# First attention: projections in pieces between the first maxima's products, q and k blocks turned by fp32r products

## What was changed

The projections of tiles 5, 6 and 7 are cut into chunks that stand between the first group's products, and so do two turned stacks and, after the last four products, one product with zeros each. The bias goes into the projection as two fp32r products with a high and a low part. The stacks are turned by an ordinary fp32r product with an identity instead of an fp32 transpose. There are 10 products with zeros at the start where there were 12. The identity's load goes from SyncE's queue to ScalarE's, VectorE's clearing of the second and third k buffer is spread between the copies, and ScalarE copies tile 4 before the first k strips. Declarations of buffers and semaphores are left out of the diff.

```diff
-            sp.dma_start(ident[:], eye).then_inc(got["eye"], 16)
...
-            def project0(t):
-                if t == 0:
-                    pe.wait_ge(got["wqkv"], 16)
-                    pe.wait_ge(got["bqkv"], 16)
-                    pe.wait_ge(pool_init, 1)
...
-                for c in range(KC):
-                    nc.tensor.matmul(bank[bank0(t)][:, 0:192], xT0[:, c, t * P:(t + 1) * P], w_qkv[:, c, :],
-                                     start=(c == 0), stop=False)
-                nc.tensor.matmul(bank[bank0(t)][:, 0:192], ones_row[:], b_qkv[:], start=False, stop=True)\
-                    .then_inc(pe_qkv0, 1)
+            def project0(t, chunks=range(KC)):
+                if chunks[0] == 0:
+                    if t == 0:
+                        pe.wait_ge(got["wqkv"], 16)
+                    if t <= TB or t == TB + 2:
+                        pe.wait_ge(got_xT[t if t <= TB else TB + 1], 16)
+                    if t in (2, 3):
+                        pe.wait_ge(dve_qkv0, t - 1)
+                to = bank[bank0(t)][:, 0:192]
+                for c in chunks:
+                    nc.tensor.matmul(to, xT0[:, c, t * P:(t + 1) * P], w_qkv[:, c, :], start=(c == 0), stop=False)
+                if chunks[-1] == KC - 1:
+                    if t == 0:
+                        pe.wait_ge(dve_bias, 1)
+                        pe.wait_ge(pool_init, 1)
+                    nc.tensor.matmul(to, ones_row[:], bias_hi[:], start=False, stop=False)
+                    nc.tensor.matmul(to, ones_row[:], bias_lo[:], start=False, stop=True).then_inc(pe_qkv0, 1)
+
+            def stay_warm(products):
+
+                for _ in range(products):
+                    nc.tensor.matmul(bank[6], zeros[:, 0:P], zeros[:], start=True, stop=True)
...
             def transpose_heads(to, rows, g):
                 for t in range(TB):
-                    mm = nc.tensor.transpose(bank[to][:, t * P:(t + 1) * P],
-                                             rows[:, t, 4 * g:4 * g + 4, :].rearrange("p h e -> p (h e)").bitcast(F32), ident[:])
+                    mm = nc.tensor.matmul(bank[to][:, t * P:(t + 1) * P],
+                                          rows[:, t, 4 * g:4 * g + 4, :].rearrange("p h e -> p (h e)"), unit[:],
+                                          start=True, stop=True)
...
-            for _ in range(12):
+            for _ in range(10):
                 nc.tensor.matmul(bank[2], zeros[:, 0:P], zeros[:], start=True, stop=True)
-            for t in range(6):
+            for t in range(5):
                 project0(t)
             transpose_stack(0)
             transpose_stack(1)
-            project0(6)
-            scores_for_max(0, range(2))
-            project0(7)
-            for m in range(2, 16):
-                scores_for_max(0, range(m, m + 1))
-                if m in (3, 5):
-                    transpose_stack((m + 1) // 2)
+            project0(5, (0, 1))
+            for m in range(16):
+                scores_for_max(0, (m,))
+                if m < 2:
+                    project0(5, (2 + m,))
+                elif m < 10:
+                    project0(6 + (m - 2) // 4, ((m - 2) % 4,))
+                elif m in (10, 11):
+                    transpose_stack(m - 8)
+                elif WARM:
+                    if m == 12:
+                        pe.wait_ge(act_qkv1, 3)
+                    stay_warm(WARM)
...
+            act.dma_start(ident[:], eye).then_inc(got["eye"], 16)
             stack_q0()
+            evacuate_qkv1(TB)
             evacuate_stack(0)
-            for t in range(TB, TILES):
+            for t in range(TB + 1, TILES):
                 evacuate_qkv1(t)
...
-            for group in range(3):
-                nc.vector.memset(KM[group][:].bitcast(F32), 0.0).then_inc(dve_zero, 1)
-            for t in range(TB):
-                evacuate_qkv(t)
+            nc.vector.memset(KM[0][:].bitcast(F32), 0.0).then_inc(dve_zero, 1)
+            dve.wait_ge(got["bqkv"], 16)
+            step(nc.vector.tensor_copy(bias_hi[:], b_qkv[:]))
+            tt(bias_lo[:], b_qkv[:], bias_hi[:].bitcast(F32), ALU.subtract).then_inc(dve_bias, 1)
+            nc.vector.memset(KM[1][:].bitcast(F32), 0.0).then_inc(dve_zero, 1)
+            evacuate_qkv(0)
+            nc.vector.memset(KM[2][:, 0:2].bitcast(F32), 0.0)
+            evacuate_qkv(1)
+            nc.vector.memset(KM[2][:, 2:4].bitcast(F32), 0.0).then_inc(dve_zero, 1)
+            dve.wait_ge(got["eye"], 16)
+            nc.vector.tensor_copy(unit[:], ident[:]).then_inc(dve_unit, 1)
+            evacuate_qkv(2)
+            evacuate_qkv(3)
             stack0()
```

More of the change, by code:

```diff
@@ L42 @@
 STACKS_ON_VECTOR = (1,)
+WARM = 1
 STACK_STEP = {(0, 0): 4, (1, 0): 5, (2, 0): 6, (3, 0): 7}
@@ L128, in build @@
         b_qkv = sb("b_qkv", [1, 192], F32, s0)
-        ones_row = sb("ones_row", [1, P], F32, s0)
+        unit = sb("unit", [P, P], F32R, s0)
+        bias_hi = sb("bias_hi", [1, 192], F32R, s0)
+        bias_lo = sb("bias_lo", [1, 192], F32R, s0)
+        ones_row = sb("ones_row", [1, P], F32R, s0)
         qkv = sb("qkv", [P, B, 3, TB, HD0], F32, s0)
@@ L203, in build @@
         act_T = sem("act_T")
-        act_K, dve_zero = sem("act_K"), sem("dve_zero")
+        act_K, dve_zero, dve_bias = sem("act_K"), sem("dve_zero"), sem("dve_bias")
+        dve_unit = sem("dve_unit")
         act_W = sem("act_W")
@@ L396, in _ @@
             ms(half[:], -0.5)
-            ms(ones_row[:], 1.0)
+            ms(ones_row[:].bitcast(F32), 1.0)
             for b in range(B):
@@ L528, in transpose_stack @@
                     pe.wait_ge(got["eye"], 16)
+                    pe.wait_ge(dve_unit, 1)
                 if n < 2:
```

## The computation

```
qk = (x @ Wqk_w.T + Wqk_b)              # 128 columns: 8 heads of 8, q and k interleaved
v  = (x @ Wv_w.T + Wv_b)                # 64 columns
scores = einsum(q, k)                   # 8 heads per sequence, 512 x 512 each
attn = softmax(scores) / 8.0
out = einsum(attn, v) @ Wo_w.T + Wo_b
x = layernorm(x + out)
x = layernorm(x + ffn0(x)); x = layernorm(x + attn1(x)); x = layernorm(x + ffn1(x))
```

## Where the time went without the edit

| | before |
|---|---|
| median of 3 runs | 581.49 us (581.46 to 582.3) |
| profiled execution | 581.52 us, span 579.3 us |
| PE busy | 554.2 us (96%) |
| DVE busy | 313.5 us (54%) |
| ACT busy | 200.6 us (35%) |
| POOL busy | 329.2 us (57%) |
| mean granted TensorE clock | 0.98 |

### One profiled run, no edit

One profiled execution on the slowest core, in us unless ns is written; L12 is line 12 of the kernel. 1 busy time (PEld: TensorE's weight loads), 2 busy tenths in 40 slices (PEclk: granted clock), 3 DMA queues, 4 the chain that ended last, 5 costly groups with the idle time before them and its releaser, 6 DMA issues.

```text
span 579.3 us, 9053 instructions
## 1 busy us (share of the span) xinstructions
PE 554.2 (96%) x3574; PEld 438.1 (76%) x3574; DVE 313.5 (54%) x458; ACT 200.6 (35%) x342; POOL 329.2 (57%) x324
## 2 busy tenths in 40 slices
PE   9999989999999999999999997999996889999996
PEld 5665655788888888888888885888885678888884
DVE  4576657473465354221005678898997455544065
ACT  0437756232222222220000104786887343333000
POOL 2265601007798657657589785446655358977511
PEclk9969999999999999999999998999997999999998
DMA  8211100003544532111123222322221013222112
GB/s 299 84 36 39 55 19 2 0 1 114 197 144 134 194 125 66 50 50 54 56 54 102 62 92 63 94 64 57 58 70 43 1 36 92 91 75 73 53 54 91
DMA packets 24699, 44.12 MB, mean 76 GB/s; under 512 B 2513, under 2 KB 5842, under 8 KB 24658
## 3 DMA queue, kind: packets, MB, share of 16 engines
q1 hardware_dynamic: 20144, 34.50, 20.2%
q10 hardware_dynamic: 4514, 9.05, 4.4%
HBM read 37.25 MB, written 2.10 MB: 68 GB/s over the span
## 4 chain that ended last, share of the span: by engine, by line
PE 68%; issue 13%; POOL 12%; ACT 4%; DVE 3%; POOLq 0%; DVEq 0%; ACTq 0%
PE banks L494 20%; PE banks L496 19%; PE banks L498 14%; PE banks L595 3%; PE banks L575 3%; PE banks L553 2%; POOL z L371 2%; PE banks L512 2%; POOL ring L483 2%; POOL vs L378 2%; DVE smax L1127 2%; POOL cT L369 2%; POOL rstd L353 2%; POOL ring L479 1%; ACT vbd L1036 1%
## 5 line engine op out<-in xcount | busy, mean ns | idle before, releaser
L494 PE MATMUL banks<-xh,ring 128*128 128x512 f32 x400 | 159.1, 398 | 3.8 <-issue 3.4
L496 PE MATMUL banks<-xl,ring 128*128 128x512 f32 x400 | 157.3, 393 | 0.0
L483 POOL TENSOR_TENSOR ring<-raw,ring 128x512 fp32r<-128x512 f32 x75 | 100.2, 1336 | 5.9
L494 PEld LDWEIGHTS banks<-xh,ring 128*128 128x128 f32 x400 | 76.1, 190 | 20.5 <-issue 4.0
L496 PEld LDWEIGHTS banks<-xl,ring 128*128 128x128 f32 x400 | 76.1, 190 | 16.2 <-issue 0.5
L498 PE MATMUL banks<-xh,ring 128*128 128x512 f32 x224 | 87.2, 389 | 0.0
L479 POOL TENSOR_TENSOR ring<-raw,uscale 128x512 fp32r<-128x512 f32 x42 | 44.6, 1062 | 72.9 <-PE banks L498 50.5
L494 PE MATMUL banks<-ring,hid 128*128 128x512 f32 x184 | 71.8, 390 | 0.0
L498 PE MATMUL banks<-ring,hid 128*128 128x512 f32 x184 | 71.6, 389 | 0.0
L963 ACT CAST hid<-hf 128x512 fp32r<-128x512 f32 x46 | 28.5, 621 | 112.4 <-DVE hf L1218 75.2
L353 POOL TENSOR_TENSOR rstd<-mv,half 128x1 f32<-128x1 f32 x32 | 19.3, 604 | 80.3 <-DVE mv L1194 79.4
(11 more groups left out here) (128 smaller groups left out, 915.9 us busy)
## 6 DMA issues: line engine op xcount, KB each, us to landing
raw<-units SPq DMA_DIRECT2D x87, 256.0 KB, 2.7
scan<-units ACTq DMA_DIRECT2D x8, 1024.0 KB, 5.7
kbd<-kT SPq DMA_DIRECT2D x32, 128.0 KB, 2.4
x_tok<-x SPq DMA_DIRECT2D x1, 2048.0 KB, 10.0
out<-x_tok SPq DMA_DIRECT2D x8, 256.0 KB, 2.0
xT<-xT SPq DMA_DIRECT2D x4, 256.0 KB, 4.5
xT<-xT SPq DMA_DIRECT2D x2, 512.0 KB, 6.6
bias<-b SPq DMA_DIRECT2D x1, 768.0 KB, 4.4
```

Of the source, the lines that this page charges most:

```text
L483: nc.gpsimd.tensor_tensor(lo, w, hi.bitcast(F32), ALU.subtract).then_inc(w_ready, 1)
L494: nc.tensor.matmul(psum, sh, mh, start=first, stop=False)
L496: mm = nc.tensor.matmul(psum, sh, ml, start=False, stop=last and sl is None)
```

## Timing with the edit

Change in run time: -1.2%.

The changed kernel takes 575.31 us (median of 4 runs, 571.64 to 576.73), the kernel before 581.82 us (4 runs, 581.46 to 582.3). The ratio is 0.988, with an interval of 0.9844 to 0.9916: 6.5 us faster. The profiled execution took 575.31 us, with a span of 573.3 us against 579.3.

What follows compares the result with a forecast made beforehand. TensorE and VectorE by turns were taken to bound the path up to the second exponential, TensorE behind it. Terms of 4.4, 0.4, 0.5 and 2.7 us summed to 8.0 us, so 573.5 us, range 571.0 to 576.8 us.

Steps and rivals of the forecast that it cites:

- last terms: First attention, if TensorE holds 2.4 GHz: last six reductions no longer late, 0.5 us; work before the second exponential, 2.7 us.
- The way to no gain that the prediction named: First group's maxima: clock falls earlier, turns take about 18 us instead of 13.3, giving back 4.4 us; near 582 us.
- half-way case: First attention: the clock is lost only behind the maxima, for a total of about 577 us.
- The head, up to the first maximum's product: Kernel start: the first maximum's product starts near 16.5 us instead of 20.95 us, 4.4 us earlier.
- two first products with zeros fewer: Kernel start: two warming products dropped give 0.9 us, 5.19 / 12 each, if the inputs have landed.
- The other terms of the head: Before the first maximum's product: tile 5's projection leaves, 2.0 us; tile 6's, about 1.0 us exposed; biases perhaps 0.5 us.
- The two fp32r bias products: Projections before the first maximum's product: biases as two fp32r products perhaps save 0.5 us.
- The maxima: First group's reductions: 0.4 us net from a wait removed against longer turns, plus 0.5 us from reductions no longer late.
- The wait of 1.2 us before the third reduction: First group's maxima: this wait goes, against turns growing from 0.65 to perhaps 0.70 us; net 0.4 us.
- From the last reduction to the second exponential: Turning and score products before the second exponential take about half at 2.4 GHz: 2.7 us.
- Turning by fp32r products: Turns by fp32r products instead of fp32 transposes: counted as free.
- the last term: Turning and score products before the second exponential, at 40.31 us, take about half at full clock: 2.7 us.

## Looking back

### Why the prediction was right, and where its terms were off

The prediction was 573.5 us, in 571.0 to 576.8; measured were 575.31 us. Its mechanism, an earlier start of the first maxima and a clock that no longer falls, is what the traces show, and the main cause is these two together. They were separated by undoing one at a time, in one profile for each kernel. The stretch compared runs from the start of the second tile's projection to the feed-forward's first product, since what lies before it varies from run to run by when TensorE reaches full speed. In this stretch the changed kernel is 6.26 us shorter than the kernel before (89.17 us against 95.43). With the projections alone back in their old places 2.45 us of that was lost, with the clock at 1.00. With the four products with zeros behind the last maxima products alone left out 2.30 us was lost, with the clock at 0.50 from about 29.5 to 36.3 us. With both undone 5.40 us was lost and the kernel took as long as before (ratio 0.9996, 0.998 to 1.0012).

*The step that was not argued right: what holds the clock.* The prediction's last terms (0.5 us for reductions that are no longer late, 2.7 us behind the maxima) stand under the condition that TensorE stays busy enough for 2.4 GHz. The only work that it put into the turns (one maximum's product and what stands behind it) were the chunks of projection; it did not speak of the four products with zeros. The chunks alone do not do it. With the turns filled by chunks, and without the four products, the clock still went to 1.2 GHz; with those four products and the old, mostly empty turns it stayed at 2.4 GHz. The way to no gain that the prediction named, a clock that falls all the same and earlier, did not come. Its half-way case, a clock lost only behind the maxima and about 577 us, is what the kernel without the four products shows: 578.46 us, outside the range. So the forecast came out by four products that its working does not name, and that part of it is luck.

*The head, up to the first maximum's product: 4.4 us forecast, 3.56 us measured.* The sum had 0.9 us for two first products with zeros fewer. In the profile of the changed kernel they gave 0.09 us (the second tile's projection at 7.94 us instead of 8.03): the first projection began 0.79 us earlier, but eight of its products took 2.28 us instead of 1.46. Its weight loads show half speed there. In the changed kernel (columns: shortest, median and longest ns, first and last start):

```profile
L516 PEld LDWEIGHTS banks<-w_qkv,xT x8: 190/337/337, 4.9 to 7.1; 128*128 128x128 f32 x8
```

and in the kernel before:

```profile
L512 PEld LDWEIGHTS banks<-w_qkv,xT x8: 190/190/331, 5.8 to 7.1; 128*128 128x128 f32 x8
```

Over the eight profiles of these kernels, ten first products against twelve put the second tile 1.1 us earlier, so the term was about right on the mean and this one run had little of it. The other terms of the head hold: tile 5's projection left it (2.01 us), and between the first turned stack and the first product 1.89 us pass instead of 2.84. The two fp32r bias products save 0.12 us for each tile (a tile takes 1.89 us instead of 2.01), 0.5 us over four tiles as forecast.

*The maxima: 0.9 us forecast (0.4 for the wait that goes less the longer turns, 0.5 for the clock), 0.38 us measured.* The wait of 1.2 us before the third reduction did go, and so did the 0.5 us of late reductions. The forecast set 0.8 us against them, sixteen turns of 0.70 us instead of 0.65. Measured were 1.3 us, and in another place: in three turns the two bias products follow a chunk, TensorE is late by 0.41 to 0.46 us each time, and VectorE waits. The other turns keep VectorE at 0.65 us.

*From the last reduction to the second exponential: 2.7 us forecast, 2.45 us measured.* Most of what the full clock gives is paid out here, where the turned maxima and the score products are on the path. With one product with zeros put behind each of twelve of the first group's products of the kernel before, and nothing else, the clock stayed at 1.00 and the feed-forward started 3.10 us earlier, counted from the second tile: 2.47 us of that from the last reduction to the second exponential, 0.60 us in the reductions.

*Turning by fp32r products, counted as free:* right. With the fp32 transposes put back the stretch from the second tile to the feed-forward was 0.15 us shorter. The Trainium skill, "TensorE: Matmul & The Clock Gate", Part 4, says that PE-mode transposes do not count as busy in the same way. Here that made no difference that can be seen: the clock was 1.00 through the attention either way. The Trainium skill, "Perfetto Trace Analysis", Transposes, advises a transpose over an ordinary product. Here four fp32r products start 0.50 us before the next four and four transposes 0.49 us, so neither is better in time.

*The end.* What was gained by the feed-forward (6.35 us) came through to the span but for 0.35 us. Both profiles spend about the same time at half speed behind it (a mean clock of 0.94 between 420 and 480 us, or 7.2 us). Among the profiles this time varies from 3.6 to 13.2 us, so that the two agree there is luck. Of the 8.0 us forecast 6.39 us came; the 1.6 us that lack are the head (0.84), the maxima (0.52) and the last term (0.25).

Open: why the clock falls when it does. It fell 21.9 us after the start of the second tile's projection in the kernel before, 22.2 us in the new order without the four products and 21.0 us in the old order without them. In the old order with them the first of the four comes 21.3 us after that start (its weight load at 28.03 us), and the clock had not fallen by then. So that one profile could have had a later fall in any case, and it is the ten runs of either kind (mean clock 0.984 to 0.994 with the four products, 0.975 to 0.979 without) that show what the products do. What sets the moment of the fall these runs do not show.

### What to carry to other kernels

Where TensorE waits turn by turn for a slower engine, look at the granted clock of the stretch behind it: here most of the loss (about 2.5 of 3.1 us) was not in the turns, where the other engine sets the pace, but in the products that are on the path after them. Two things that look like one (real work moved into the turns, and idle products for the clock) should be tried apart. Here four products of 128x512 were worth 2.3 to 2.95 us, and moving ten chunks of projection and two turned stacks into the turns 2.45 to 3.1 us, the higher figure where the other was missing. And work put into the turns of another engine has to fit turn by turn: turns with a chunk alone fitted (0.55 to 0.73 us beside reductions of 0.65 us), and the three with two bias products more (1.15 us) cost 1.3 us.

### What the runs showed of the hardware

The clock fell although TensorE was never idle for long: in the kernel before, where it fell at about 29.9 us, the profile lists 0.6 us of waits for VectorE between 24 and 30 us in three pieces, the longest 0.2 us. From 25 to 30 us TensorE was busy for 4.05 of 5 us there and for 4.24 us in the new order without the four products, where the clock fell at about 29.5 us; it was busy for 4.21 us in the old order with them, where the clock stayed at 1.00. The busy share of the profile did not tell here which way it goes.

In the first 4.5 to 7 us TensorE is at half speed though the granted clock is listed as 1.00: in the kernel before, twelve products of 512 columns start 0.43 us apart (5.19 us), where the products with zeros between the maxima take 0.23 us, and in the changed kernel weight loads of 128 columns take 337 ns where they take 190 later. When it ends varies by run: one run with ten first products had every weight load of its first projection at 190 ns, from 4.7 us on, and the changed kernel's profile most of them at 337 ns.

The spread of the changed kernel (571.64 to 576.73 us) has a visible counterpart in falls of the clock around the second layer's attention, which the change does not touch. The same two windows in three kernels, with the granted clock as the third figure from the end: first the changed kernel with the fp32 transposes put back (span 569.2 us), then the changed kernel (573.3), then the one with twelve first products with zeros instead of ten (575.6):

```profile
430.00:450.00 20.00, 15.88 (x244) 13.14 (x244) 12.85 (x23) 11.15 (x20) 11.03 (x15) 1.00 0.01 3
450.00:470.00 20.00, 18.17 (x76) 14.61 (x77) 10.19 (x16) 8.93 (x14) 10.67 (x13) 0.91 0.14 39
```

```profile
430.00:450.00 20.00, 15.25 (x229) 12.65 (x230) 10.03 (x16) 11.84 (x22) 8.04 (x14) 0.83 0.05 15
450.00:470.00 20.00, 16.11 (x74) 12.79 (x74) 11.42 (x23) 8.04 (x13) 10.02 (x11) 1.00 0.05 14
```

```profile
430.00:450.00 20.00, 14.87 (x230) 12.11 (x228) 10.20 (x15) 11.78 (x21) 8.36 (x14) 0.83 0.06 16
450.00:470.00 20.00, 17.01 (x72) 13.20 (x65) 10.62 (x22) 7.66 (x13) 7.87 (x9) 0.83 0.00 1
```

A window of 20 us with a mean clock of 0.83 was at half speed for 6.8 us (0.17 x 20 / 0.5), one with 0.91 for 3.6 us. By this working the three spent 3.6, 6.8 and 13.6 us of these 40 at half speed, and from the feed-forward's first product to the end they took 473.1, 476.2 and 478.0 us.
